# A router's logits in four column quarters, and identity products of TensorE inside the large norms

## The edit

In the router the rows of `rw2` are padded to 32 columns and become the weights, and the hidden rows of a block the moving side: product m writes the partial logits of hidden block m to partitions 32m to 32m+31, 448 tokens wide. VectorE copies these to SBUF, and a product with `fold`, four small identities below each other, sums the four parts for each tile, so that the logits lie by tokens as before. The hidden rows have two buffers, and the up-projection of the next block is issued ahead of the partial logits of this one. The bias is added once at the end. GpSimd builds the padding and `fold` at the start of the stage.

In the norms over 16 tiles alone (`g.T > 2`), TensorE multiplies a bf16 identity of 128 x 128 by four copies of itself (512 columns) into bank 7: once after each tile's moments, and twice behind the turned tiles of each of the four parts.

```diff
+def keep_busy(nc, g, bank, count):
+
+    for _ in range(count):
+        nc.tensor.matmul(g.ps[:, bank, :].rearrange("p (a n) -> p a n", a=4), g.ident_b[:], under(g.ident_b[:], 4),
+                         start=True, stop=True)
+
+
+IDLE_BANK = 7
...
 def normalize(nc, g, name, src, loads=(), turn=True, dst=None, twice=False, ahead=()):
...
         @block.tensor
         def _(pe):
+            if g.T > 2:
+                for t in range(g.T):
+                    pe.wait_ge(s["sum"], t + 1)
+                    keep_busy(nc, g, IDLE_BANK, 1)
             if turn:
                 for n in range(PARTS):
                     pe.wait_ge(s["normal"], n + 1)
                     turn_tiles(nc, g, dst, s["turned"], n * g.NB // PARTS, (n + 1) * g.NB // PARTS)
+                    if g.T > 2:
+                        keep_busy(nc, g, IDLE_BANK, 2)
...
 def capped_experts(nc, g, w, sb):
...
-    hT = sb("f1_router_hT", [128, FB, g.W])
+    hT, parts, fold = sb("f1_router_hT", [128, 2, FB, g.W]), sb("f1_parts", [128, 2, g.W]), sb("f1_fold", [128, E])
+    part_of = lambda m: slice(PAD * m, PAD * m + PAD)
+    PARTS, LOGITS, EARLIER, TOTAL = 4, 6, 0, 1
...
+            link(nc.gpsimd.memset(rw2[:, :, E:PAD], 0.0))
+            for m in range(FB):
+                link(nc.gpsimd.tensor_copy(fold[part_of(m), :], g.ident[part_of(m), PAD * m:PAD * m + E]))
...
         @block.tensor
         def _(pe):
-            for b in range(g.NB):
+            def up(b):
                 for m in range(FB):
                     if b:
                         pe.wait_ge(s["hidden"], FB * (b - 1) + m + 1)
                     nc.tensor.matmul(g.ps[:, m, 0:g.W], rw1[:, m * 128:(m + 1) * 128], g.xnT[:, b * g.W:(b + 1) * g.W],
                                      start=True, stop=True).then_inc(s["up"], 1)
+
+            def partial_logits(b):
                 pe.wait_ge(s["hidden"], FB * (b + 1))
+                if b == 0:
+                    pe.wait_ge(s["ranked"], FB + 1)
+                if b > 1:
+                    pe.wait_ge(s["parts_kept"], b - 1)
+                for m in range(FB):
+                    last = nc.tensor.matmul(g.ps[part_of(m), PARTS + b % 2, 0:g.W], rw2[:, m, :], hT[:, b % 2, m, :],
+                                            start=True, stop=True)
+                last.then_inc(s["parts"], 1)
+
+            def logits(b):
+                pe.wait_ge(s["parts_kept"], b + 1)
                 for j in range(g.BT):
-                    for m in range(FB):
-                        last = nc.tensor.matmul(g.ps[0:P, 4 + b % 2, j * E:(j + 1) * E], hT[:, m, j * P:(j + 1) * P],
-                                                rw2[:, m, :], start=(m == 0), stop=(m == FB - 1))
+                    t = b * g.BT + j
+                    last = nc.tensor.matmul(g.ps[0:P, LOGITS, t * E:(t + 1) * E], parts[:, b % 2, j * P:(j + 1) * P],
+                                            fold[:], start=True, stop=True)
                 last.then_inc(s["logits"], 1)
-                if b % 2:
-                    pe.wait_ge(s["logits_kept"], b + 1)
+
+            for b in range(g.NB):
+                up(b)
+                if b > 1:
+                    logits(b - 2)
+                if b > 0:
+                    partial_logits(b - 1)
+            logits(g.NB - 2)
+            partial_logits(g.NB - 1)
+            logits(g.NB - 1)
             pe.wait_ge(s["chosen"], 1)
...
         @block.scalar
         def _(act):
             for b in range(g.NB):
-                if b:
-                    act.wait_ge(s["logits"], b)
+                if b > 1:
+                    act.wait_ge(s["parts"], b - 1)
...
         @block.vector
         def _(dve):
             link = in_order(dve, s["steps"])
             for b in range(g.NB):
-                dve.wait_ge(s["logits"], b + 1)
...
+                dve.wait_ge(s["parts"], b + 1)
+                if b > 1:
+                    dve.wait_ge(s["logits"], b - 1)
+                nc.vector.tensor_copy(parts[:, b % 2, :], g.ps[:, PARTS + b % 2, 0:g.W]).then_inc(s["parts_kept"], 1)
+            dve.wait_ge(s["logits"], g.NB)
+            nc.vector.tensor_tensor(r.logits[:], g.ps[0:P, LOGITS, 0:g.T * E].rearrange("p (t e) -> p t e", t=g.T),
+                                    under(r.bias[:], g.T), ALU.add).then_inc(s["logits_kept"], 1)
```

More of the change, by code:

```diff
@@ L1584, in capped_experts @@
 def capped_experts(nc, g, w, sb):
-    E, F, CAP = 8, 512, 512
+    E, F, CAP, PAD = 8, 512, 512, 32
     FB = F // 128
@@ L1590, in capped_experts @@
     b1, b2 = sb("f1_b1", [128, E, FB]), sb("f1_b2", [E, D])
-    rw1, rb1, rw2 = sb("f1_rw1", [D, F]), sb("f1_rb1", [128, FB]), sb("f1_rw2", [128, FB, E])
+    rw1, rb1, rw2 = sb("f1_rw1", [D, F]), sb("f1_rb1", [128, FB]), sb("f1_rw2", [128, FB, PAD])
     r, earlier_tiles = Routing(g, sb, "f1", E), sb("f1_earlier_tiles", [P, g.T])
@@ L1594, in capped_experts @@
         (rw1[:], w["L1_ffn_rw1"]), (rb1[:], w["L1_ffn_rb1_cols"]),
-        (rw2[:], w["L1_ffn_rw2"].rearrange("(m p) e -> p m e", p=128)), (r.bias[:], rows(w["L1_ffn_rb2"], P)),
+        (rw2[:, :, 0:E], w["L1_ffn_rw2"].rearrange("(m p) e -> p m e", p=128)), (r.bias[:], rows(w["L1_ffn_rb2"], P)),
         (b1[:], w["L1_ffn_eb1_cols"]),
@@ L1604, in capped_experts @@
     before = sb("f1_before", [P, own.T, E])
-    with stage(nc, "f1_route", "ranked", "up", "hidden", "logits", "logits_kept", "steps", "gap", "exp", "chosen",
-               "counts") as (block, s):
+    with stage(nc, "f1_route", "ranked", "up", "hidden", "parts", "parts_kept", "logits", "logits_kept", "steps", "gap",
+               "exp", "chosen", "counts") as (block, s):
         @block.gpsimd
@@ L1623, in _ @@
                                      start=True, stop=True).then_inc(s["up"], 1)
+            def partial_logits(b):
                 pe.wait_ge(s["hidden"], FB * (b + 1))
+                if b == 0:
[8 more added lines that the diff above has]
+                pe.wait_ge(s["parts_kept"], b + 1)
                 for j in range(g.BT):
-                    for m in range(FB):
-                        last = nc.tensor.matmul(g.ps[0:P, 4 + b % 2, j * E:(j + 1) * E], hT[:, m, j * P:(j + 1) * P],
-                                                rw2[:, m, :], start=(m == 0), stop=(m == FB - 1))
+                    t = b * g.BT + j
+                    last = nc.tensor.matmul(g.ps[0:P, LOGITS, t * E:(t + 1) * E], parts[:, b % 2, j * P:(j + 1) * P],
+                                            fold[:], start=True, stop=True)
                 last.then_inc(s["logits"], 1)
-                if b % 2:
-                    pe.wait_ge(s["logits_kept"], b + 1)
+            for b in range(g.NB):
[7 more added lines that the diff above has]
+            logits(g.NB - 1)
             pe.wait_ge(s["chosen"], 1)
-            nc.tensor.matmul(g.ps[0:P, 6, 0:g.T * E], earlier[:], chosen[:].rearrange("p t e -> p (t e)"),
+            nc.tensor.matmul(g.ps[0:P, EARLIER, 0:g.T * E], earlier[:], chosen[:].rearrange("p t e -> p (t e)"),
                              start=True, stop=True)
-            nc.tensor.matmul(g.ps[0:P, 7, 0:g.T * E], g.ones[0:P, 0:P], chosen[:].rearrange("p t e -> p (t e)"),
+            nc.tensor.matmul(g.ps[0:P, TOTAL, 0:g.T * E], g.ones[0:P, 0:P], chosen[:].rearrange("p t e -> p (t e)"),
                              start=True, stop=True).then_inc(s["counts"], 1)
@@ L1641, in _ @@
             for b in range(g.NB):
-                if b:
-                    act.wait_ge(s["logits"], b)
+                if b > 1:
+                    act.wait_ge(s["parts"], b - 1)
                 for m in range(FB):
                     act.wait_ge(s["up"], FB * b + m + 1)
-                    nc.scalar.activation(hT[:, m, :], g.ps[:, m, 0:g.W], ACT.Relu, bias=rb1[:, m:m + 1])\
+                    nc.scalar.activation(hT[:, b % 2, m, :], g.ps[:, m, 0:g.W], ACT.Relu, bias=rb1[:, m:m + 1])\
                         .then_inc(s["hidden"], 1)
@@ L1654, in _ @@
             for b in range(g.NB):
-                dve.wait_ge(s["logits"], b + 1)
[L1656 to L1660, removed]
+                dve.wait_ge(s["parts"], b + 1)
[5 more added lines that the diff above has]
+                                    under(r.bias[:], g.T), ALU.add).then_inc(s["logits_kept"], 1)
+            dve.wait_ge(s["logits_kept"], 1)
+            dve.wait_ge(s["ranked"], FB + E + 3)
             best_two(nc, g, link, r.logits, E, r)
@@ L1669, in _ @@
             dve.wait_ge(s["counts"], 1)
-            link(nc.vector.tensor_copy(total[:], g.ps[0:P, 7, 0:g.T * E].rearrange("p (t e) -> p t e", t=g.T)))
+            link(nc.vector.tensor_copy(total[:], g.ps[0:P, TOTAL, 0:g.T * E].rearrange("p (t e) -> p t e", t=g.T)))
             link(nc.vector.tensor_tensor(counted[:], total[:], over(earlier_tiles[:], E), ALU.mult))
@@ L1674, in _ @@
                 link(nc.vector.tensor_tensor(before[:, t, :], before[:, t - 1, :], total[:, t - 1, :], ALU.add))
```

(2 more changed lines are left out.)

## The computation

```python
def _layernorm(x, axis=-1, eps=1e-05):
    m = jnp.mean(x, axis=axis, keepdims=True)
    v = jnp.var(x, axis=axis, keepdims=True)
    return (x - m) / jnp.sqrt(v + eps)
...
x = x + _L1_ffn_ref(_layernorm(x, axis=-1), ...)
...
def _L1_ffn_ref(x, rw1, rb1, rw2, rb2, ew1, eb1, ew2, eb2):
    logits = jax.nn.relu(x @ rw1 + rb1) @ rw2 + rb2          # 128 -> 512 -> 8
    vals, ids = jax.lax.top_k(logits, K)                     # K = 2
    probs = jax.nn.softmax(vals, axis=-1)
    ...
    m = jax.nn.one_hot(ids_f, E, dtype=jnp.int32)
    pos = jnp.cumsum(m, axis=0) - 1                          # over all tokens
    pos_tok = jnp.take_along_axis(pos, ids_f[:, None], axis=1)[:, 0]
    keep = (pos_tok < CAP).astype(x.dtype)                   # CAP = 512
    ...
    h = jax.nn.relu(jnp.einsum('enc,ech->enh', disp, ew1) + eb1[:, None, :])
    eo = jnp.einsum('enh,ehc->enc', h, ew2) + eb2[:, None, :]
    y = eo[ids_f, pos_c] * (probs_f * keep)[:, None]
```

## Where the time went without the edit

| | before |
|---|---|
| median of 3 runs | 2090.7 us (2084.61 to 2122.1) |
| profiled execution, own time | 2085.44 us |
| its span, slowest core (5) | 2083.7 us |
| spans of the 8 cores | 2070.3 to 2083.7 us |
| TensorE busy, weight loads busy | 1664.2 us (80%), 1361.5 us (65%) |
| VectorE, ScalarE, GpSimd busy | 1274.8, 998.1, 691.5 us |
| mean granted clock of TensorE, slowest core | 0.864 |
| granted clock in the 11 us from the start of each 16-tile norm (14, 250, 465, 700, 820, 1472 us) | 1.00, 0.50, 0.50, 0.50, 0.50, 0.63 |
| granted clock in the router, 1494 to 1504, 1504 to 1514, 1514 to 1518, 1518 to 1524, 1524 to 1532 us | 0.67, 0.67, 0.50, 0.89, 1.00 |
| next stretch: picking the best two, 1532 to 1541 us; experts from 1541 to 1551, 1551 to 1561 us | 0.55; 0.55, 1.00 |

### Profiler output for the unedited kernel

One profiled execution on the slowest core, in us unless ns is written; L12 is line 12 of the kernel. 1 busy time (PEld: TensorE's weight loads), 2 busy tenths in 40 slices (PEclk: granted clock), 3 DMA queues, 4 the chain that ended last, 5 costly groups with the idle time before them and its releaser, 6 DMA issues. The chain is left out here.

```text
span 2083.7 us, 40331 instructions; the slowest of 8 cores (2070.3 to 2083.7 us)
## 1 busy us (share of the span) xinstructions
PE 1664.2 (80%) x15868; PEld 1361.5 (65%) x15868; DVE 1274.8 (61%) x2660; ACT 998.1 (48%) x1765; POOL 691.5 (33%) x593
## 2 busy tenths in 40 slices
PE   5989669978899797799999999999576445336596
PEld 2656447757799597688888888888465224325484
DVE  2676567643777665578777877787213299534373
ACT  3544235647688342567666766675122122012361
POOL 4390178836888341221222222221101012111210
PEclk9999779988999897799999999999677665556598
DMA  2000023202121002112211221120300200000300
GB/s 62 2 2 2 16 115 131 108 11 77 39 84 36 6 1 52 41 62 68 67 53 62 69 67 52 63 69 24 87 1 8 74 25 13 1 11 10 85 24 19
DMA packets 49172, 93.84 MB, mean 45 GB/s; under 512 B 12949, under 2 KB 31904, under 8 KB 48986
## 3 DMA queue, kind: packets, MB, share of 16 engines
q1 hardware_dynamic: 37202, 84.83, 12.9%
q10 hardware_dynamic: 11784, 6.45, 1.3%
HBM read 91.06 MB, written 0.20 MB: 44 GB/s over the span
## 5 line engine op out<-in xcount | busy, mean ns | idle before, releaser
L2149 ACT ACTIVATE x_sc<-x_sc 125x896 f32<-125x896 f32 x216 | 207.2, 959 | 219.8 <-DVE x_sc L2217 214.7
L2034 PE MATMUL ps<-x_tok,x_sc 125*64 125x97 f32 x5184 | 273.2, 251 | 0.0
L2217 DVE TENSOR_TENSOR x_sc<-x_sc,ps 125x896 f32<-125x896 f32 x216 | 218.8, 1082 | 62.4 <-PE ps L2015 62.4
L2034 PEld LDWEIGHTS ps<-x_tok,x_sc 125*64 125x64 f32 x5184 | 234.2, 138 | 17.1 <-issue 13.1
L2109 POOL TENSOR_TENSOR x_diag<-ident,x_negmax 112x448 fp32r<-112x448 f32 x36 | 33.6, 932 | 524.2 <-DVE x_negmax L2209 524.2
L2144 ACT COPY x_sc<-ps 125x448 f32<-125x448 f32 x432 | 200.9, 560 | 10.5 <-PE ps L2002 9.1
L2000 PE MATMUL ps<-x_q_high,x_k_high 96*125 96x448 f32 x432 | 170.5, 395 | 26.2 <-ACT x_sc L2144 17.1
L2200 DVE TENSOR_TENSOR x_top<-x_top,x_sc 125x896 f32<-125x896 f32 x144 | 157.3, 1092 | 19.3 <-ACT x_sc L2144 4.9
L1464 POOL TENSOR_TENSOR f_h_low<-f_h,f_h_high 128x448 fp32r<-128x448 f32 x128 | 153.9, 1224 | 37.3 <-ACT f_h_high L1500 35.6
L2002 PE MATMUL ps<-x_q_high,x_k_low 96*125 96x448 f32 x432 | 163.4, 378 | 0.0
L2001 PE MATMUL ps<-x_q_low,x_k_high 96*125 96x448 f32 x432 | 163.2, 378 | 0.0
(11 more groups left out here) (517 smaller groups left out, 4016.2 us busy)
## 6 DMA issues: line engine op xcount, KB each, us to landing
x_tok<-in_ctx SPq DMA_DIRECT2D x36, 568.4 KB
x_kT<-in_ctxT SPq DMA_DIRECT2D x36, 562.5 KB
x_raw<-in_ctx SPq DMA_DIRECT2D x32, 568.4 KB
f_gates<-gate_rows SPq DMA_DIRECT2D x8, 896.0 KB
f_w<-in_L_ffn_ew SPq DMA_DIRECT2D x12, 256.0 KB
f_raw<-in_L_ffn_WfcT SPq DMA_DIRECT2D x10, 256.0 KB
f_raw<-in_L_ffn_WprojT SPq DMA_DIRECT2D x10, 256.0 KB
x_top_tok<-in_ctx SPq DMA_DIRECT2D x4, 568.4 KB
```

The source lines that it names most:

```text
L2034: last = nc.tensor.matmul(mixed_of[side(j), k, 0:DC + 1], sc[:, n % 2, c, at:at + SIDE], tok[:, n % CONTEXTS, c, :], start=(c == 0 and k = ...
L2149: nc.scalar.activation(part, part, ACT.Exp).then_inc(s["probs"], 1)
L2217: nc.vector.tensor_tensor(part, part, under(g.ps[0:LP, SHIFTS, 0:R], CE), ALU.add).then_inc(s["shifted"], 1)
```

## A guess before measuring

The prediction took two stages as the bound, the capped experts' router, set by TensorE, and the six norms over 16 tiles. 14 to 15 us saved, some 2 back, fillers zero: 2090.7 - 13 = 2078 us, range 2064 to 2092.

## Timing with the edit

The kernel now needs 1.1% less time.

| | before | after |
|---|---|---|
| median | 2087.65 us (4 runs) | 2064.15 us (4 runs) |
| ratio, after to before | | 0.9894, 95% interval 0.9864 to 0.9924 |
| span of the profiled execution, slowest core | 2083.7 us | 2062.5 us |
| router's stage, mean of 8 cores | 39.2 us | 24.0 us |
| of it with the clock at half | 20.4 us | 6.1 us |

The ratio is about 22 us. The router's stage is counted from its first product to VectorE's first step of picking the best two, in the traces of all cores, and "at half" is the time in it in which the granted clock was 0.50. The page after has these lines for those shown of before.

The account below looks back on a forecast made before the run.

Parts of the forecast that it names:

- The router's size: Capped experts' router: the stage was to take 23 us instead of 37.8, saving 14 to 15 us.
- the up-projection's eight records take 3.0 us at half clock: Router, each block: the products for the hidden rows were to stay at 3.0 us.
- The 0.38 us for 448 columns at half: Router's wide products: 0.38 us each at half clock; a block's eight 3.0 us in sequence, 0.75 us if quarters overlap.
- a block at half clock at 5 to 7 us: Router: one block was to cost 5 to 7 us at half clock against 10.5, and less at full.
- Some 2 us go back, since the experts behind it begin sooner after the slow stretch: Experts behind the router: some 2 us of the router's saving were to be lost there.
- The wait for ScalarE goes, since the next block's up-projection fills it: Router, each block: TensorE's 0.7 us wait for ScalarE was to vanish, filled by the next block's up-projection.
- The fillers at zero net: Six norms over 16 tiles: the added products were to bring zero net, plus or minus 8 us.
- up to 3.9 us of delay: Norms over 16 tiles: 16 fillers, 6.8 us, and two behind each part were to delay each norm while clock is half.
- The rise that the prediction expected 5 to 8 us sooner in the shared experts: Shared experts: the clock's rise, seen at 485 us, might come 5 to 8 us sooner, worth half of that.
- The router's own norm then waits for loads until 1494, so there cost and gain are both lost: Norm ahead of the router: it waits for loads until 1494 us, so fillers there were to cost and gain nothing.

## Review

### Why the prediction was right in its total and wrong in several of its steps

The change took the kernel from 2087.65 to 2064.15 us, ratio 0.9894 (0.9864 to 0.9924). The forecast was 2078 us, within 2064 to 2092; the time lies at the lower edge, since a gain of 13 us was forecast (14 to 15 from the router, 2 lost again behind it, nothing from the fillers) and one of 22 measured.

**Main cause: the router's logits.** The router's stage, from its first product to picking the best two, makes the hidden rows (the up-projection) and from them the logits, before in products with only 8 moving columns, now in products of 448 columns that go to four column quarters. With this part of the change alone the kernel ran at 0.9931 of the time before (0.9885 to 0.9976), about 14 us, and the router's stage fell from 39.2 to 24.9 us, 23.9 on the six cores that were granted the full clock (24.0 in the whole change). Two things make up these 15 us. First, the four wide products of a block overlap in their column quarters: 0.89 us for their eight records, against 3.13 us when all four went to one quarter, and the stage then took 32.7 us; so the overlap is worth about 8.8 us (32.7 - 23.9). Second, the clock: with the wide products in one quarter a block took as long as a block of before at full clock, 7.20 and 7.14 us, and the stage was still 6.5 us shorter, because the clock stood at half for 4.4 us instead of 20.4. On the slowest core before, it rose 4.5 us into the router and fell again among the records of 8 columns. It did so too where nothing but the order of the old products was new and TensorE had been busy without a gap for 6.80 us.

Column quarters are what the Trainium skill advises for so few output columns: its page "TensorEngine Tiling (Array Packing)", under "Performance Considerations", swaps the stationary and the moving side and splits the columns in four where the moving side has 32 columns. Under "Overview" the same page puts the speedup of a small dimension of 32 or fewer at up to 4x; the trace agrees, with 3.13 / 0.89 = 3.5.

**The router's size, 23 us forecast for the stage, 24.0 measured: near by two errors that cancel, which is luck.** The prediction said that the up-projection's eight records take 3.0 us at half clock and eight wide ones 0.75 to 3.0. The eight take 6.0 at half (a record each 0.75 us) and 3.1 at full; the kernel before had shown them at 5.46 us. The 0.38 us for 448 columns at half came from the shared experts, whose operands are of the type fp32r, with one record for a product; an fp32 product leaves two records of twice that. The prediction also put a block at half clock at 5 to 7 us. It would have been about 9 us, an estimate from rows: 6.0 for the up-projection, and 1.59 and 1.66 for the wide records and the fold (the product that sums the four parts), as the last block after has them at half. In fact the clock rose after 3 to 6 us and a block took 4.8 us.

**"Some 2 us go back, since the experts behind it begin sooner after the slow stretch": not seen.** From the end of the router's stage to the start of the next norm, which is picking the best two and the experts, the mean of cores was 45.5 us before and 45.3 after.

**"The wait for ScalarE goes, since the next block's up-projection fills it": true, and not what paid.** The new order with the old products shortened the stage by 5 us, to 33.9, and left the kernel at 0.9988 (0.9944 to 1.0033). The new products in the old order brought the stage to 24.1 us and the kernel to 0.9937 (0.9884 to 0.9990), with a block of 4.89 us against 4.79 in the new order.

**"The fillers at zero net": the step whose mechanism failed.** The fillers are the products in the norms whose result nobody reads. Alone they gave 0.9951 (0.9906 to 0.9996), about 10 us and at least 1; the forecast was 0, plus or minus 8. The prediction had TensorE at half through the whole norm, 6.8 us of fillers and up to 3.9 us of delay. There was no delay in the norm ahead of the shared experts: the clock rose 3 to 4 us after the fillers began, 16 of them took 5.3 us and ended 0.2 us before the first normalized tiles, TensorE turned these 5.85 us after the norm's start as before, and the norm became shorter, 10.9 us against 11.3. Ahead of layer 1's cross attention the clock, which before had fallen within 3.3 us of the norm's start, stayed up for over 12. (On the slowest core before, this norm starts at 816.4 us, not at 820, and the one ahead of the shared experts at 461.4, not at 465, as the table of before has them; in the first 11 us of the former the clock was 0.64 on average, not 0.50.) In the 25 to 44 us from the start of three norms the granted clock went from 0.54, 0.66 and 0.65 to 0.80, 0.86 and 0.76. The rise that the prediction expected 5 to 8 us sooner in the shared experts came 2.6 us sooner on the slowest core, 21.0 us after the norm's start against 23.6; before that the clock had been up for 10.2 us and down again for 6.8. The gain in the stages behind is small in each, as foreseen: on the mean of cores and over six kernels without fillers and two with them, 0.6 us in the shared experts, 1.0 in layer 1's attention (half of it from one kernel that took 3 us more there), 2.1 in its cross attention, 0.7 in layer 0's. These and the norms add up to some 5 us. The rest lies in two stages (layer 0's attention and the norm of layer 1's cross attention) that differ by as much between kernels whose code there is the same; what the fillers do in them stays open. The norm ahead of layer 0's cross attention became 0.3 us longer, 21.0 against 20.6.

**"The router's own norm then waits for loads until 1494, so there cost and gain are both lost": held.** Its fillers raised the clock in the norm, it fell again during 12 us of waiting, and the router was no shorter with the fillers (24.0 us) than without (23.9 us on the six cores with the full clock).

What stays open is why the clock falls among narrow records on some cores earlier than on others. With a wide product behind every eight narrow records, four cores had one short dip and four had several. The four with one were those whose clock had first risen within 3.7 us of the router's start; on the others it rose at 5.0 us or later.

### What to carry to other kernels

A product with few moving columns is paid in weight loads, and its records can cost the clock besides: make the long side move, and give output of 32 columns or fewer to the four column quarters, so that the products overlap. Before reordering a stage for overlap between engines, ask whether the narrow products are the cost; here the order alone shortened the stage by 5 us and the form alone by 15. When a cost is taken from a row, take it from a product of the same type: fp32r rows gave half of what fp32 products cost. Products whose result nobody reads paid here, some 10 us over six norms of which about 5 can be placed, where TensorE would idle anyway, where they ended before the next real operand was there, and where TensorE's work followed; ahead of a wait for loads they bought nothing.

### What the runs showed of the hardware that was not expected

- TensorE's granted clock fell from 1.00 to 0.50 while the engine was busy without a gap: all 6.80 of 6.80 us, the last 2.9 of them in fp32 records of 8 columns (new order, old products).
- Eight fp32 records of 448 columns with 32 weight columns took 3.13 us into one column quarter, added up in one place, and 0.89 us when successive products went to different quarters, both at full clock.
- Sixteen bf16 products of 512 columns, each behind a tile's moments, brought the clock from 0.50 to 1.00 within about 4 us in the norm ahead of the shared experts, where the idle norm of before left it at 0.50 for all of its 11 us.
- On two cores of one run the granted clock rose to 0.81 instead of 1.00 in the router (20.5 us on one of them), and the stage took 28.1 and 27.7 us against 23.9 on the other six.
